# Perceiver layer with a mixture of experts: in the inversion of the routing, one of three one-hot tiles a pair moves from VectorE to ScalarE

## The chip, the cores and the metric

The kernel runs on one NeuronCore of a Trainium2 chip, in one launch. The metric is the device time in microseconds (us), the median of the timed runs. The five engines are TensorE (PE; PEld is its weight load), VectorE (DVE), ScalarE (ACT), GpSimd (POOL) and SyncE (SP). They run their own instruction streams and wait for one another by semaphores. All arrays are float32 unless said otherwise.

## The reference

A residual stream `x` of 64 x 32 tokens, 256 wide, goes through a cross attention, a self attention and a mixture of experts. Only the last one matters here:

```python
def routing(x2d, gate_w):                      # 2048 tokens, 32 experts
    logits = x2d @ gate_w.T
    rw = softmax(logits); scores = sigmoid(logits)
    _, sel = top_k(scores, 4)
    w = take_along_axis(rw, sel, -1)
    return w / w.sum(-1, keepdims=True), sel

x = layernorm(x)
w, sel = routing(x, gate_w)
cw_large = zeros((T, 32)).at[rows, sel].add(w)
cw_small = zeros((T, 16)).at[rows, sel // 2].add(w)
large = moe(x, Wg, Wu, Wd, cw_large)            # silu(x Wg) * (x Wu) * cw, then Wd
small = moe(x, cWg, cWu, cWd, cw_small)         # shared weights of a pair of experts
out = residual + large + 0.05 * small
```

The factor 0.05 is `SMALL_SCALE`; the kernel multiplies the shared `cWd` weights by it once.

## The kernel before

The program has four phases with a barrier of all engines behind each block: queries, cross attention, self attention, and the experts. The experts have two blocks, `phase_route` (L1389 on) and `phase_tiles` (L1653 on).

`phase_route` normalises the 16 tiles of 128 tokens, computes the logits, finds the four best experts of each token, and gives each of the 8192 token-expert assignments a slot, so that each expert's assignments fill whole tiles of 128 rows (`slots`). Meanwhile SyncE loads the experts' weights (`wgu` in four parts, then `wd`) and stores the normalised tokens and their weights as `token_rows`.

Then the slots have to be inverted: the tile stage wants to know, for each tile and each of its 128 rows, which token stands there. The kernel does it by matmuls, in the loop at L1587 on. It runs over NS = 64 steps s, called pairs here: one of the 16 token tiles n and one of the four choices k. For each, VectorE writes three one-hot tiles in bfloat16: `at_place` (L1591: 128 partitions x 128, one where the column is the token's row in its tile), and the two halves of `at_tile`, 128 x 96 each (one where the column is the token's tile): half 0 (L1592) is multiplied by the turn s + 1, half 1 (L1593) by the lane, the token's partition number `part_f`. TensorE (L1647) multiplies `at_place` transposed by both halves, 192 columns, and adds up all 64 in one PSUM bank: `turns` and `lanes`. VectorE then works out the row numbers `from_row` and `to_row` from them (L1602 to L1609), and with the block's end the tile stage begins: GpSimd gathers the rows (L1693).

The one-hot tiles stand in a ring of ONE_HOT = 8. From the ninth pair on VectorE waits for `one_hot_used`, which TensorE increments with each matmul; TensorE waits for `one_hot_ready`, which VectorE increments with half 1. ScalarE takes no part in the loop: behind its last Exp it waits for `wd_loaded` and scales the 16 shared blocks of `wd`, 4096 columns, in one activation (L1489). SyncE closes the block on `rows_stored`, `gu_loaded` and `wd_scaled`.

Before the loop VectorE counts the tiles of each expert, works out the offsets (up to L1573), computes the second half of the routing weights (`weights(1)`) and waits for `pos_mm`, the prefix sums of TensorE, for L1577. The small constants are written by GpSimd (L1454 to L1462) and cast by ScalarE (L1472 to L1476, `consts_cast`).

`phase_tiles` runs over NTILE tiles with gathers, two groups of weight matmuls a tile (L1806, L1824), and scatters, and adds up the four rows of each token at the end.

Of the kernel before, what the change touches and what calls it, by code (L numbers as in the profile page):

```python
# [22 lines left out]
I32 = mybir.dt.int32  # L23
BF16 = mybir.dt.bfloat16
ALU = mybir.AluOpType
ACT = mybir.ActivationFunctionType
AX = mybir.AxisListType.X

P = 128
# [1352 lines left out]
def phase_route(nc, t, X, ident, mv, rstd, ps, wgu, wd, first_tile, end_tile, from_row, to_row, offsets, ends, rows):  # L1382
# [3 lines left out]
    NS = NT * TOP  # L1386
    ONE_HOT = 8
    ctx = ExitStack()
    with ctx:  # L1389
# [18 lines left out]
        part_i, part_f = sb("part_i", [P, 1], I32), sb("part_f", [P, 1])  # L1408
        pad_i, pad_row = sb("pad_i", [P, NTP], I32), sb("pad_row", [P, NTP])
        tile_n, tile_r = sb("tile_n", [P, NE]), sb("tile_r", [P, NE])  # L1410
        base = sb("base", [P, NE])
# [18 lines left out]
        chosen_ready, pos_mm, count_mm = sem("chosen_ready"), sem("pos_mm"), sem("count_mm")  # L1430
        one_hot_ready, one_hot_used, inv_mm = sem("one_hot_ready"), sem("one_hot_used"), sem("inv_mm")
        at_ready, offsets_mm = sem("at_ready"), sem("offsets_mm")
        block = ctx.enter_context(nc.Block())

        @block.sync
        def _(sp):
            sp.dma_start(gate[:, :, :], t["gateT"].rearrange("(c p) e -> p c e", p=P)).then_inc(g_loaded, 16)
            for g in range(NG):
                cols = slice(g * NC * GU_CHUNK // NG, (g + 1) * NC * GU_CHUNK // NG)
                sp.dma_start(wgu[:, cols], t["eGU"][:, cols]).then_inc(gu_loaded, 16)  # L1440
                sp.wait_ge(xn_ready, g + 1)
                sp.dma_start(rows[g * GW:(g + 1) * GW, 0:D].rearrange("(n p) d -> p n d", p=P), xn[:, g * GT:(g + 1) * GT, :]).then_inc(rows_stored, 16)
            sp.dma_start(wd[:, :], t["eWd"]).then_inc(wd_loaded, 16)
            for h in range(2):
                tiles, tokens = slice(h * NT // 2, (h + 1) * NT // 2), slice(h * T // 2, (h + 1) * T // 2)
                sp.wait_ge(weight_ready, h + 1)
                sp.dma_start(rows[tokens, D:XW].rearrange("(n p) e -> p n e", p=P), weight[:, tiles, :]).then_inc(rows_stored, 16)
            sp.wait_ge(rows_stored, 16 * (NG + 2))
            sp.wait_ge(gu_loaded, 16 * NG)
            sp.wait_ge(wd_scaled, 1)  # L1450

        @block.gpsimd
        def _(pool):
# [4 lines left out]
            nc.gpsimd.iota(pad_i[:, :], pattern=[[P, NTP]], base=PAIRS, channel_multiplier=1).then_inc(consts_ready, 1)  # L1458
            nc.gpsimd.iota(part_i[:, :], pattern=[[0, 1]], base=0, channel_multiplier=1).then_inc(consts_ready, 1)
            pool.wait_ge(pool_step, 1)  # L1460

# [4 lines left out]
        def _(act):  # L1466

            for n, tiles in enumerate((slice(0, NT - GT), slice(NT - GT, NT))):
                act.wait_ge(var_ready, n + 1)
                act.activation(std[:, tiles], rstd[:, tiles], ACT.Sqrt).then_inc(std_ready, 1)  # L1470
            act.wait_ge(consts_ready, 5)
            act.activation(ones[:, :], ones_f[:, :], ACT.Copy).then_inc(consts_cast, 1)  # L1472
            act.activation(earlier[:, :], earlier_f[:, :], ACT.Copy).then_inc(consts_cast, 1)
            act.activation(iota_b[:, :], iota_i[:, :], ACT.Copy).then_inc(consts_cast, 1)
            act.activation(part_f[:, :], part_i[:, :], ACT.Copy).then_inc(consts_cast, 1)
            act.activation(pad_row[:, :], pad_i[:, :], ACT.Copy).then_inc(consts_cast, 1)  # L1476
            for g in range(NG):
                bank = g % 2 * 2
# [4 lines left out]
            for h in range(2):  # L1483
                tiles = slice(h * NT // 2, (h + 1) * NT // 2)
                act.wait_ge(shift_ready, h + 1)
                act.activation(expd[:, tiles, :], shifted[:, tiles, :], ACT.Exp).then_inc(exp_ready, 1)
            act.wait_ge(wd_loaded, 16)
            shared = wd[:, :].rearrange("p (c b d) -> p c b d", c=NC, b=3)[:, :, 1, :]
            act.activation(shared, shared, ACT.Copy, scale=SMALL_SCALE).then_inc(wd_scaled, 1)  # L1489

        @block.vector
        def _(dve):
# [54 lines left out]
            for g in range(NG):  # L1547
# [9 lines left out]
            steps.then(v.tensor_scalar(tile_n[:, :], tile_r[:, :], ROUND, ROUND, ALU.add, ALU.subtract))  # L1557
            dve.wait_ge(consts_cast, 5)
            steps.then(v.tensor_tensor_scan(end_tile[:, :], f32(ones[:, 0:NE]), tile_n[:, :], 0.0, ALU.mult, ALU.add))
# [14 lines left out]
                                   op0=ALU.mult, op1=ALU.add).then_inc(at_ready, 1)  # L1574
            weights(1)
            dve.wait_ge(pos_mm, 1)
            steps.then(v.tensor_tensor(slot[:, :, :], ps[:, 0, :].rearrange("p (n e) -> p n e", n=NT),  # L1577
# [9 lines left out]
            for s in range(NS):  # L1587
                n, k, b = s // TOP, s % TOP, s % ONE_HOT
                if s >= ONE_HOT:
                    dve.wait_ge(one_hot_used, s - ONE_HOT + 1)  # L1590
                v.tensor_scalar(at_place[:, b, :], iota_b[:, :], place[:, n, k:k + 1], None, ALU.is_equal)  # L1591
                v.tensor_scalar(at_tile[:, b, 0, :], iota_b[:, 0:NTP], which[:, n, k:k + 1], s + 1.0, ALU.is_equal, ALU.mult)  # L1592
                v.tensor_scalar(at_tile[:, b, 1, :], iota_b[:, 0:NTP], which[:, n, k:k + 1], part_f[:, :],  # L1593
                                ALU.is_equal, ALU.mult).then_inc(one_hot_ready, 1)
# [17 lines left out]
        def _(pe):  # L1612
# [32 lines left out]
            for s in range(NS):  # L1645
                pe.wait_ge(one_hot_ready, s + 1)
                last = nc.tensor.matmul(ps[:, 2, 0:2 * NTP], at_place[:, s % ONE_HOT, :], at_tile[:, s % ONE_HOT].rearrange("p a n -> p (a n)"),  # L1647
# [260 lines left out]
```

## Time and profile before

| | |
|---|---|
| time, median of 3 runs | 1123.89 us (1121.75 to 1124.52) |
| profiled execution: its time, its span | 1119.8 us, 1117.9 us |
| TensorE busy | 1015.8 us, 91% |
| VectorE busy | 651.2 us, 58% |
| ScalarE busy | 494.5 us, 44% |
| GpSimd busy | 389.1 us, 35% |
| mean granted clock of TensorE | 0.948 of full speed |
| inversion: first compare, last matmul | 785.29 us, 819.47 us |
| first gather of the tile stage | 822.93 us |

Times in the profile count from the first instruction. A busy share is an average over all stages; what one stage's instructions are worth is read from the stretch in which they run. A duration is not what an instruction costs its engine where instructions overlap: then the distance from start to start counts. "Idle before" is the engine's idle time ahead of an instruction, with what ended it.

### The profile page before, as it was taken

The numbers are of one execution on the slowest core, as the hardware profiler recorded it, in microseconds if no ns is written. First come the engines' busy times: TensorE is split into PE (matmuls) and PEld (weight loads), VectorE is DVE, ScalarE is ACT, GpSimd is POOL, SyncE is SP. The second block draws the span as 40 slices with busy tenths as digits, with TensorE's granted clock in tenths as the row PEclk, the third lists the DMA queues.
The fourth block names the chain that finished last, engine by engine and source line by source line (L and its number), as shares of the span: only waits on it lengthen the run. The fifth ranks groups of instructions, "written<-read, shape, count | busy, mean of one in ns | idle before, by whom it ended". The sixth has DMA issues, their size and how long they took to land. (4 is left out here: it accounts for less than half of the span.)

```text
span 1117.9 us, 32371 instructions
## 1 busy us (share of the span) xinstructions
PE 1015.8 (91%) x11812; PEld 806.7 (72%) x11812; DVE 651.2 (58%) x1986; ACT 494.5 (44%) x1049; POOL 389.1 (35%) x470
## 2 busy tenths in 40 slices
PE   2699999999999995999999999868569999999997
PEld 2588888888888884788888888767136666666663
DVE  6657777777777777365454554655953333333335
ACT  4566666666666654433332333321114444444440
POOL 1144444444444440240010100000036666666752
PEclk9999999999999997999999999875569999999999
DMA  6032222222222211100000000039313333333675
GB/s 181 5 63 65 58 60 59 61 58 58 59 60 59 60 38 46 46 1 1 1 2 1 0 0 1 1 106 429 152 53 99 100 101 100 99 101 101 197 209 174
DMA packets 90340, 85.72 MB, mean 77 GB/s; under 512 B 44832, under 2 KB 83168, under 8 KB 89632
## 3 DMA queue, kind: packets, MB, share of 16 engines
q1 hardware_dynamic: 80320, 57.74, 17.6%
q0 software_dynamic: 9120, 26.47, 8.2%
q10 hardware_dynamic: 832, 0.59, 0.3%
q8 instruction: 44, 0.72, 0.3%
q14 instruction: 24, 0.20, 0.1%
HBM read 67.79 MB, written 16.97 MB: 76 GB/s over the span
## 5 line engine op out<-in xcount | busy, mean ns | idle before, releaser
L1806 PE MATMUL ps<-wgu,xT_e 128*128 x380 | 160.2, 544 | 0.3 <-issue 0.3
L1756 DVE COPY aT<-ps 128x256 f32<-128x256 f32 x95 | 40.4, 425 | 163.3 <-PE ps L1815 163.3
L1693 POOL DMA_INDIRECT xg<-token_rows,from_row x95 | 92.2, 970 | 107.8 <-POOLq L1389 77.6
L1698 POOL DMA_INDIRECT pair_rows<-y,to_row x95 | 96.7, 1018 | 59.9 <-ACT y L1727 57.5
L671 ACT ACTIVATE probs<-ps,nmax 128x257 f32<-128x257 f32 x256 | 106.8, 474 | 1.9 <-DVE nmax L734 1.9
L1806 PEld LDWEIGHTS ps<-wgu,xT_e 128*128 128x128 f32 x380 | 72.7, 192 | 41.2 <-issue 36.4
L612 POOL TENSOR_TENSOR cl<-craw,ch 128x514 fp32r<-128x514 f32 x64 | 75.9, 1186 | 70.7 <-ACT ch L660 70.6
L1824 PE MATMUL ps<-wd,aT 128*128 x380 | 97.8, 380 | 0.4 <-ACT y L1727 0.4
L734 DVE TENSOR_REDUCE nmax<-ps 128x2 f32<-128x514 f32 x128 | 87.5, 685 | 6.6 <-PE ps L882 6.6
L861 PE MATMUL ps<-ch,wkv_h 128*128 128x258 f32 x256 | 78.1, 305 | 10.8 <-POOL cl L612 3.4
L1300 PE MATMUL ps<-sWo_hi,o_h 128*128 128x256 f32 x256 | 75.3, 294 | 3.9 <-DVE o_l L1166 3.9
L664 ACT ACTIVATE k<-ps,bk 128x257 f32<-128x257 f32 x128 | 61.5, 481 | 28.7 <-PE ps L861 28.7
L1300 PE MATMUL ps<-sWo_hi,o_l 128*128 128x256 f32 x256 | 73.7, 288 | 0.0
L1300 PE MATMUL ps<-sWo_lo,o_h 128*128 128x256 f32 x256 | 73.7, 288 | 0.0
L1719 ACT ACTIVATE silu<-ps 128x224 f32<-128x224 f32 x95 | 34.0, 358 | 89.5 <-PE ps L1806 89.5
L861 PE MATMUL ps<-cl,wkv_h 128*128 128x258 f32 x256 | 73.2, 286 | 0.0
L861 PE MATMUL ps<-ch,wkv_l 128*128 128x258 f32 x256 | 73.2, 286 | 0.0
L870 PE MATMUL ps<-wkv_h,ch 128*128 128x256 f32 x256 | 71.9, 281 | 0.0
L870 PE MATMUL ps<-wkv_l,ch 128*128 128x256 f32 x256 | 71.9, 281 | 0.0
L870 PE MATMUL ps<-wkv_h,cl 128*128 128x256 f32 x256 | 71.9, 281 | 0.0
L882 PE MATMUL ps<-k,q_masked 32*64 32x257 f32 x1024 | 70.3, 388 | 0.0
L1727 ACT ACTIVATE y<-ps,gain 128x256 f32<-128x256 f32 x95 | 45.1, 474 | 56.9 <-DVE mine L1749 53.2
(265 smaller groups left out, 2502.1 us busy)
## 6 DMA issues: line engine op xcount, KB each, us to landing
craw<-in_ctxT SPq DMA_DIRECT2D x64, 257.0 KB, 2.8
wgu<-in_eGU SPq DMA_DIRECT2D x4, 2560.0 KB, 17.5
wd<-in_eWd SPq DMA_DIRECT2D x1, 6144.0 KB, 34.4
wgu<-pair_rows SPq DMA_DIRECT2D x3, 2048.0 KB, 18.8
vl<-vlast_scratch SPq DMA_DIRECT2D x256, 8.0 KB, 1.7
sraw<-in_sWqkv SPq DMA_DIRECT2D x16, 192.0 KB, 2.5
resid<-in_x SPq DMA_DIRECT2D x4, 512.0 KB, 9.8
self_wraw<-in_sWo SPq DMA_DIRECT2D x2, 1024.0 KB, 9.0
```

What stands on the lines that cost most here:

```text
L612: nc.gpsimd.tensor_tensor(cl[:, u, :, 0:NK], craw[:, slot], f32(ch[:, u, :, 0:NK]), ALU.subtract).then_inc(ctx_split, 1)
L664: act.activation(k[:, u, c, :], ps[:, 4 + c, 0:NK], ACT.Identity, bias=bk[:, c:c + 1]).then_inc(k_ready, 1)
L671: act.activation(probs[:, u, r, 0:NK], ps[:, r, 0:NK], ACT.Exp, bias=nmax[:, u, r:r + 1]).then_inc(exp_done, 1)
L734: nc.vector.tensor_reduce(nmax[:, u, 2 * half:2 * half + 2], ps[:, 2 * half:2 * half + 2, 0:NK], AX, ALU.max, negate=True).then_inc(nmax_r ...
L861: last = nc.tensor.matmul(ps[:, 4 + o, 0:KP], w2[i][:, c, o * P:(o + 1) * P], c2[j][:, u, c, :], start=m == 0, stop=m == 3 * DC - 1)
L870: last = nc.tensor.matmul(ps[:, 6, kb * D:(kb + 1) * D], c2[i][:, u, c, kb * P:(kb + 1) * P], w2[j][:, c, D:2 * D], start=m == 0, stop=m = ...
L882: last = nc.tensor.matmul(ps[rows, 2 * c + g // 2, 0:NK], q[dims, u, c].rearrange("p h n -> p (h n)"), k[dims, u, c, :], start=True, stop= ...
L1300: last = nc.tensor.matmul(ps[:, 6 + j // 2, j % 2 * D:(j % 2 + 1) * D], o2[a][:, h, j * P:(j + 1) * P], W["o"][b][:, kv * SG + h, :], star ...
L1693: nc.gpsimd.indirect_dma_start(out=xg[b][:, :], out_offset=None, in_=rows, in_offset=bass.IndirectOffsetOnAxis(ap=from_row[:, i:i + 1], ax ...
L1698: nc.gpsimd.indirect_dma_start(out=pairs, out_offset=bass.IndirectOffsetOnAxis(ap=to_row[:, i:i + 1], axis=0), in_=y[i % NY][:, :], in_off ...
L1806: last = nc.tensor.matmul(ps[:, i % 2, 0:2 * UW], xT[:, i % NW, c * P:(c + 1) * P], wgu[:, bass.ds(at + c * 2 * CW, 2 * UW)], start=c == 0 ...
L1824: last = nc.tensor.matmul(ps[:, 6 + i % 2, 0:D], aT[:, i % 2, c * P:(c + 1) * P], wd[:, bass.ds(at + c * D, D)], start=c == 0, stop=c == 1)
```

## The change

VectorE writes two one-hot tiles a pair instead of three. Half 1 of `at_tile` is now written by ScalarE: half 0, which holds s + 1 or 0, times a per-partition factor `lane_scale[:, s]` = lane / (s + 1). The factors come from an iota (GpSimd), a cast (ScalarE), and a reciprocal and a multiply (VectorE, before L1577). TensorE waits for ScalarE's `lanes_ready` instead of `one_hot_ready`. The ring has 16 buffers. The shared weights are scaled in 8 activations of 2 blocks (512 columns), after lanes 40, 42 to 54; SyncE waits for all eight.

```diff
-    ONE_HOT = 8
+    ONE_HOT = 16
+        turn_i, turn_f, turn_inv = sb("turn_i", [P, NS], I32), sb("turn_f", [P, NS]), sb("turn_inv", [P, NS])
+        lane_scale = sb("lane_scale", [P, NS])
+        lanes_ready, lane_scale_ready = sem("lanes_ready"), sem("lane_scale_ready")
@@ SyncE
-            sp.wait_ge(wd_scaled, 1)
+            sp.wait_ge(wd_scaled, NC // 2)
@@ GpSimd
+            nc.gpsimd.iota(turn_i[:, :], pattern=[[1, NS]], base=1, channel_multiplier=0).then_inc(consts_ready, 1)
@@ ScalarE
-            act.wait_ge(consts_ready, 5)
+            act.wait_ge(consts_ready, 6)
+            act.activation(turn_f[:, :], turn_i[:, :], ACT.Copy).then_inc(consts_cast, 1)
...
-            act.wait_ge(wd_loaded, 16)
             shared = wd[:, :].rearrange("p (c b d) -> p c b d", c=NC, b=3)[:, :, 1, :]
-            act.activation(shared, shared, ACT.Copy, scale=SMALL_SCALE).then_inc(wd_scaled, 1)
+            pieces = NC // 2
+            act.wait_ge(lane_scale_ready, 1)
+            for s in range(NS):
+                b = s % ONE_HOT
+                act.wait_ge(one_hot_ready, s + 1)
+
+                act.activation(at_tile[:, b, 1, :], at_tile[:, b, 0, :], ACT.Copy, scale=lane_scale[:, s:s + 1]).then_inc(lanes_ready, 1)
+                piece, rest_of = divmod(s - 5 * pieces, 2)
+                if rest_of == 0 and 0 <= piece < pieces:
+                    act.wait_ge(wd_loaded, 16)
+                    both = shared[:, 2 * piece:2 * piece + 2, :]
+                    act.activation(both, both, ACT.Copy, scale=SMALL_SCALE).then_inc(wd_scaled, 1)
@@ VectorE
-            dve.wait_ge(consts_cast, 5)
+            dve.wait_ge(consts_cast, 6)
...
             weights(1)
+            steps.then(v.reciprocal(turn_inv[:, :], turn_f[:, :]))
+            v.tensor_scalar(lane_scale[:, :], turn_inv[:, :], part_f[:, :], None, ALU.mult).then_inc(lane_scale_ready, 1)
             dve.wait_ge(pos_mm, 1)
...
                 v.tensor_scalar(at_place[:, b, :], iota_b[:, :], place[:, n, k:k + 1], None, ALU.is_equal)
-                v.tensor_scalar(at_tile[:, b, 0, :], iota_b[:, 0:NTP], which[:, n, k:k + 1], s + 1.0, ALU.is_equal, ALU.mult)
-                v.tensor_scalar(at_tile[:, b, 1, :], iota_b[:, 0:NTP], which[:, n, k:k + 1], part_f[:, :],
+                v.tensor_scalar(at_tile[:, b, 0, :], iota_b[:, 0:NTP], which[:, n, k:k + 1], s + 1.0,
                                 ALU.is_equal, ALU.mult).then_inc(one_hot_ready, 1)
@@ TensorE
-                pe.wait_ge(one_hot_ready, s + 1)
+                pe.wait_ge(lanes_ready, s + 1)
```

## Rows read from the trace of the kernel before

**Rows 1.** The page: the chain that ended last, by line.

```profile
PE ps L1806 13%; PE ps L1824 7%; PE ps L1797 2%; PE ps L1815 2%; DMA wgu<-pair_rows 1%; POOL pair_rows L1698 0%; DMA pair_rows<-y,to_row 0%; DMA xg<-token_rows,from_row 0%; PE ps L1846 0%; SPq L1863 0%; POOL xg L1693 0%; DVE resid L1788 0%;
```

**Rows 2.** Timeline, first pairs; columns: start us, duration us, engine, line, operation, out<-in, count.

```profile
785.29 0.26 DVE L1591 TENSOR_SCALAR at_place<-iota_b,place 128x128 bf16<-128x128 bf16 x1
785.46 0.24 DVE L1592 TENSOR_SCALAR at_tile<-iota_b,which 128x96 bf16<-128x96 bf16 x1
785.61 0.30 DVE L1593 TENSOR_SCALAR at_tile<-iota_b,which,part_f 128x96 bf16<-128x96 bf16 x1
785.83 0.25 DVE L1591 TENSOR_SCALAR at_place<-iota_b,place 128x128 bf16<-128x128 bf16 x1
...
785.97 0.34 PE L1647 MATMUL ps<-at_tile,at_place 128*128 128x192 bf16 x1 [4.46 <-DVE at_tile L1593]
```

**Rows 3.** Groups by line over the loop, 785.2 to 819.4: busy us, mean ns, idle before.

```profile
L1647 PE MATMUL ps<-at_tile,at_place 128*128 128x192 bf16 x63 | 21.5, 341 | 16.3 <-DVE at_tile L1593 16.3
L1593 DVE TENSOR_SCALAR at_tile<-iota_b,which,part_f 128x96 bf16<-128x96 bf16 x64 | 21.1, 329 | 0.0
```

**Rows 4.** Timeline, the loop's end and the first gather.

```profile
819.47 0.34 PE L1647 MATMUL ps<-at_tile,at_place 128*128 128x192 bf16 x1 [0.19 <-DVE at_tile L1593]
819.93 0.26 DVE L1602 TENSOR_SCALAR turn<-ps 128x96 f32<-128x96 f32 x1 [0.27 <-PEq L1651]
...
822.93 1.16 POOL L1693 DMA_INDIRECT xg<-token_rows,from_row  x1 [77.60 <-POOLq L1389]
```

**Rows 5.** Timeline of ScalarE: the scaling of the shared weights.

```profile
794.77 3.62 ACT L1489 ACTIVATE wd<-wd 128x4096 f32<-128x4096 f32 x1 [24.35 <-DMA wd<-in_eWd]
```

**Rows 6.** Timeline of ScalarE: activations back to back, and the first copy behind the constants.

```profile
17.79 2.06 ACT L340 ACTIVATE rounded<-xn,shift,rs 128x256 f32<-128x256 f32 x4
...
199.92 0.83 ACT L671 ACTIVATE probs<-ps,nmax 128x257 f32<-128x257 f32 x2
200.64 0.48 ACT L664 ACTIVATE k<-ps,bk 128x257 f32<-128x257 f32 x1
...
750.37 1.03 ACT L1482 ACTIVATE x<-ps 128x1024 f32<-128x1024 f32 x1 [2.90 <-PE ps L148]
```

**Rows 7.** Groups of ScalarE by form, whole span: busy us, mean ns.

```profile
L1727 ACT ACTIVATE y<-ps,gain 128x256 f32<-128x256 f32 x95 | 45.1, 474 | 56.9 <-DVE mine L1749 53.2 <-PE ps L1824 3.7
...
L1712 ACT ACTIVATE xT_e<-ps 128x256 f32<-128x256 f32 x95 | 36.5, 384 | 36.5 <-PE ps L1797 29.2
...
L340 ACT ACTIVATE rounded<-xn,shift,rs 128x256 f32<-128x256 f32 x16 | 8.2, 588 | 0.0
...
L1476 ACT ACTIVATE pad_row<-pad_i 128x96 f32<-128x96 int32 x1 | 0.3, 266 | 0.0
```

**Rows 8.** Groups of VectorE by form: reciprocals, and 32 columns with and without a pointer.

```profile
L1190 DVE RECIPROCAL prob_inv<-prob_sum 128x16 f32<-128x16 f32 x16 | 4.0, 253 | 0.6
...
L754 DVE RECIPROCAL rs_o<-scale_o 128x1 f32<-128x1 f32 x16 | 2.4, 152 | 0.0
...
L1563 DVE TENSOR_SCALAR begun<-first_tile,part_f 128x32 f32<-128x32 f32 x1 | 0.2, 241 | 0.0
...
L1561 DVE TENSOR_SCALAR base<-first_tile 128x32 f32<-128x32 f32 x1 | 0.2, 181 | 0.0
```

**Rows 9.** Timeline ahead of the loop.

```profile
780.93 0.42 DVE L1545 TENSOR_TENSOR weight<-shift_r,inv_r 128x256 f32<-128x256 f32 x1
...
781.28 0.68 DVE L1577 TENSOR_TENSOR logits<-ps,base 128x512 f32<-128x512 f32 x1
```

**Rows 10.** Windows: length, busy us of PE, PEld, DVE, ACT, POOL, clock, DMA share, GB/s.

```profile
794.70:798.50 3.80, 2.47 (x8) 0.73 (x7) 3.80 (x23) 3.62 (x1) 0.00 (x0) 0.50 0.02 2
```

**Rows 11.** Timeline: sixteen counting matmuls; the tile stage's first group and a later one.

```profile
773.26 3.57 PE L1634 MATMUL ps<-chosen,ones_r 128*128 128x32 f32 x16 [4.53 <-DVE chosen L1532]
...
828.18 3.35 PE L1806 MATMUL ps<-wgu,xT_e 128*128 x4 [0.26 <-issue]
...
856.45 1.50 PE ps L1806 x4
```

## The prediction

> **What bounds the kernel now.** I read the page first: the chain that ended last is TensorE's, with the expert tiles' lines in front [rows 1]. That is the stage behind the one that is changed. The change touches one stage, the inversion of the routing, so I read it as a timeline. From 785.29 us VectorE issues three compares a pair without a pause: `at_place`, `at_tile` half 0, `at_tile` half 1; TensorE's matmul follows the third by 0.06 us [rows 2]. TensorE stands idle 16.3 us in the loop for the third of them, which itself has no idle time before it [rows 3]; VectorE is busy 3.80 of 3.80 us in a window in its middle [rows 10]; ScalarE runs one instruction, the scaling of `wd`, 3.62 us [rows 5]. So **VectorE sets the pace**. Its durations (0.24 to 0.30 us) overlap, so the cost is read from start to start: 0.17 from L1591 to L1592, 0.15 to L1593, and 0.22 from L1593 to the next pair [rows 2], some 0.53 together. The whole loop agrees: between its first matmul at 785.97 and its last at 819.47 are 63 pairs, 0.532 each, so the 64 take 34.0 us [rows 2, 4].
>
> Behind the loop nothing hides it: the last matmul starts at 819.47, VectorE reads its result at 819.93, and GpSimd, idle for 77.6 us, starts the first gather at 822.93 [rows 4]. The tile stage waits for that gather, and all up to the end hangs on it. A microsecond saved in the loop is one saved at the end, as long as no other condition of the block's end is later. The last load, `wd`, is ready at 794.77 [rows 5]; the DMA share from then on is 0.02, so the rows stored for the gathers are out too [rows 10]. So there are 25 us of slack.
>
> **The change part by part.**
>
> *Third compare gone from VectorE.* It carries two pointer scalars. What is left are the 0.16 (0.53 less 0.15 and 0.22) and the 0.15 from start to start, 0.31 a pair, and 64 x 0.31 = 19.8 instead of 34.0 us. That the 0.06 us by which the third interval is longer belongs to the second pointer, and not to the semaphore signal it gives, I take from two 32-column operations that both signal: 241 ns with a pointer, 181 without [rows 8]. If it were the signal, the second compare would inherit it: 0.37 a pair, 23.8 us. The waits on the ring cost nothing seen: the first pair, that has none, takes 0.54 [rows 2], the mean 0.53. I keep 0.31, with 0.37 as its upper end.
>
> *Two operations more on VectorE before the loop.* The reciprocal of 64 columns has no row; 1 column takes 152 ns and 16 take 253 [rows 8], 6.7 ns a column more, so 0.57 for 64; if the growth ended at 16 it would be 0.25. The multiply (32 columns with a pointer take 0.24, 64 about 0.26) adds some 0.2 from start to start. Together this is 0.8 us, between 0.4 and 1.0. Is it covered? The operation behind it waits for `pos_mm`, and VectorE comes to it at 781.28 straight from the last operation of `weights(1)`, which runs from 780.93 for 0.42, with no idle time marked [rows 9]. VectorE is the late one, so the 0.8 is paid in full: the loop starts at 786.1.
>
> *Lanes on ScalarE.* 64 activations of 128x96 with a pointer scale. A 96-column one without pointer takes 266 ns; the pointer adds 90 (474 against 384 at 256 columns): 0.36 each [rows 7]. Back to back they overlap. Four of 588 ns with two pointers take 2.06 us [rows 6, 7], that is 0.491 from start to start, 0.097 less than the duration, and `k` starts 0.72 behind two `probs` that need 0.83, across a wait [rows 6]. So 0.36 - 0.09 = **0.266 us a lane**. The nearest other row, two `probs` in 0.83, gives 0.36 a step at 257 columns, or 0.225 with 161 columns less at the 0.84 ns worked out below; the other end is no overlap, 0.36. I take 0.266, since four in a row with signals of SBUF sources are nearest to it. It is below VectorE's 0.31, so ScalarE follows VectorE, each lane 0.06 us behind its compare.
>
> *`wd` in eight pieces.* Each is 512 columns. 0.266 us at 96 columns and 3.62 at 4096 [rows 5, 7] make 0.84 ns a column, so 0.61 us, and with the overlap 0.52 from start to start; 8 x 0.52 = 4.2 us, which now stands in the stream of the lanes, behind lanes 40, 42 to 54. What queues behind each piece are the lanes, and behind those TensorE and, through the ring, VectorE. The first piece's wait for `wd_loaded` is free: lane 40 is reached at 799.0, four microseconds after 794.77. If the load came later than that, every lane behind it would wait; nothing in the change moves the load.
>
> *The sum.* First compare 786.1; its half 0 ends some 0.16 + 0.25 later, lane 0 starts at 786.6. Lanes 0 to 39 at VectorE's pace: 40 x 0.31 = 12.4, so 799.0. Then ScalarE is the bound: 24 x 0.266 + 8 x 0.52 = 10.5, so it would be free at 809.5; the last lane starts 0.27 earlier and ends at 809.6. Hand-over 0.06, matmul 0.34, hand-over 0.12 [rows 4]: VectorE reads at 810.2 instead of 819.93, **9.7 us earlier**.
>
> *Ring of 16.* During the pieces ScalarE needs 16 x 0.266 + 4.2 = 8.4 us for pairs that VectorE makes in 5.0. It falls 3.4 us back, 11 pairs, and with TensorE's latency 13: under 16. VectorE does not stall, and with 8 it would, without moving the end, since ScalarE's work is the last either way. The ring is costed at nothing.
>
> *TensorE.* Its wait moves from VectorE's signal to ScalarE's. At the 1.2 GHz level that stands in this stage [rows 10], 128 weight columns and 192 streamed ones make 0.11 and 0.16 us; in series 0.27, under 0.31. Sixteen accumulating matmuls in 3.57 us come at 0.21 each (3.57 less one duration, by 15), less than the 0.34 of one matmul here [rows 2, 11], so they do overlap.
>
> *Constants.* One more iota on GpSimd, and one more cast on ScalarE, 64 columns, under the 0.27 us of the 96-column cast [rows 7]. Both lie before the copy at 750.37, ahead of which ScalarE stands idle 2.90 us [rows 6]: nothing. Should that cover be gone, it costs 0.4.
>
> Everything behind 819.93 shifts as it is. Only TensorE's clock need not: the tile stage begins at the 1.2 GHz level and its first group takes 3.35 us, later 1.50 at 2.4 GHz [rows 11]. The clock need not rise at the same point of the work; one group more or less at the low level is 1.85 us less the part already lost, so I allow 1.5 us to either side.
>
> The profiled execution took 1119.8 us at a span of 1117.9, so it comes to 1110.1; it was 4.1 us below the median of the three runs, 1123.89. The same 9.7 off the median gives **1114.2 us**.
>
> **A rule against the change.** The trace's row is the overlap of 0.09 us between activations with SBUF sources [rows 6]. The Trainium skill, page "Advanced Engine Details and Errata", section The Read-Write Bubble, says that on ScalarE and VectorE memory latency is exposed between instructions because the bus is pipelined only inside one. By that lanes would follow one another by their full duration, which is the first rival below; the rows speak for a partial overlap. The skill's page "ScalarE: Activation LUTs", section Rules for kernel authors, puts multiplies on VectorE, not ScalarE. [...]
>
> **The rivals.**
> 1. *Lanes do not overlap* when each waits for a fresh signal: 0.36 a lane and 0.61 a piece. ScalarE is the bound from the start: 786.6 + 64 x 0.36 + 8 x 0.61 = 814.5, a gain of about 5.4, 1118.5 us. For it: no row shows lanes each with a wait. Against: [rows 6]. Chance 0.14.
> 2. *TensorE becomes the bound*, load and matmul in series at 1.2 GHz, 0.10 + 0.34 = 0.44 a pair: 28.2 us from 787.0, so 815.2, a gain of 4.8, 1119.1 us. Against: [rows 11]. Chance 0.08.
> 3. *Slower: the hand-over runs in series.* If a lane were only issued once VectorE had stopped, or VectorE held while ScalarE reads, a pair costs 0.27 + 0.06 + 0.36 + 0.06 = 0.75, 48 us, a loss of 15 and 1139 us. It decides from a period of 0.45 a lane, where the 34.0 us are used up by 64 lanes, 4.2 of pieces and 0.8 of preparation. Against: VectorE had no idle time in the loop, the 3.6 us among them in which ScalarE scaled `wd` [rows 10]. Chance 0.03.
> 4. *The change does not shorten VectorE's pair*, because its pace was set elsewhere: then only the 0.8 is added, 1124.7 us. Against: VectorE busy all the time, TensorE waiting for it [rows 3, 10]. Chance 0.03.
> 5. *The inversion ends earlier but the gain is given back*, by the clock in the tile stage or another wait at the block's end: gain 2 to 4, about 1121 us. Chance 0.06.
> 6. *More than 11 us*, with lanes at 0.225 and the clock rising earlier in the tile stage: about 1112 us. Chance 0.04.
>
> **How the numbers follow.** The forecast has 0.62. The bounds of its terms (0.37 a pair: gain 7.3; lanes at 0.225: 10.2; preparation 0.4 to 1.0; clock 1.5) make it 1111 to 1118, with the runs' own scatter of some 1.5 us 1110 to 1119. To hold 8 in 10 the range takes in rivals 1 and 2: 1110.0 to 1120.5. About 0.3%, 3.4 us, is what can be told from no change. Faster by more: 0.62 + 0.14 + 0.08 + 0.04 and a third of rival 5, 0.90; within: 0.07; slower: rival 3, 0.03.
>
> **What would show it.** Of the changed kernel: VectorE's `at_place` compares 0.31 apart up to the end, with no idle time; lanes of 0.36 us, 0.31 apart before lane 40 and 0.27 apart behind lane 55; pieces of 0.61; VectorE ready about 3.5 us before the last lane; the first gather near 813.2. Lanes over 0.33 apart early on make rival 1, TensorE without idle time rival 2. The forecast is wrong if a wait of VectorE on the ring appears before the pieces, if lane 40 waits for `wd`, or if the loop starts later than 786.5.

## The result and the profile after

| | before | changed |
|---|---|---|
| median | 1123.41 us (4 runs, 1121.75 to 1124.52) | 1111.55 us (4 runs, 1110.84 to 1113.35) |
| profiled execution: its span | 1117.9 us | 1110.1 us |
| ratio, 95% interval | | 0.9902 (0.9882 to 0.9923) |
| the same, second measurement | | 0.9899 (0.9884 to 0.9914) |

The kernel is about 1% faster, and both intervals lie wholly under 1. The interval of the first ratio is a gain of 8.7 to 13.3 us of 1123.41, that of the second 9.7 to 13.0; the forecast was 9.7.

The rows of the changed kernel that answer to [rows 9] and [rows 2] are these, from its timeline (start us, duration us, engine, line, operation):

```profile
781.30 0.42 DVE L1560 TENSOR_TENSOR weight<-shift_r,inv_r 128x256 f32<-128x256 f32 x1
...
781.64 0.54 DVE L1591 RECIPROCAL turn_inv<-turn_f 128x64 f32<-128x64 f32 x1
...
782.22 0.25 DVE L1592 TENSOR_SCALAR lane_scale<-turn_inv,part_f 128x64 f32<-128x64 f32 x1
782.39 0.68 DVE L1594 TENSOR_TENSOR logits<-ps,base 128x512 f32<-128x512 f32 x1
...
786.40 0.25 DVE L1608 TENSOR_SCALAR at_place<-iota_b,place 128x128 bf16<-128x128 bf16 x1
786.57 0.24 DVE L1609 TENSOR_SCALAR at_tile<-iota_b,which 128x96 bf16<-128x96 bf16 x1
786.72 0.25 DVE L1608 TENSOR_SCALAR at_place<-iota_b,place 128x128 bf16<-128x128 bf16 x1
...
806.36 0.25 DVE L1608 TENSOR_SCALAR at_place<-iota_b,place 128x128 bf16<-128x128 bf16 x1
```

The reciprocal and the multiply stand between `weights(1)` and L1594, the old L1577: that operation now starts 1.09 us behind the last one of `weights(1)`, where it was 0.35. They cost 0.74. Then two compares a pair, from 786.40 to the next pair at 786.72; the last pair begins at 806.36.

ScalarE's timeline, where instructions of one line are merged with their count:

```profile
786.91 12.98 ACT L1499 ACTIVATE at_tile<-at_tile,lane_scale 128x96 bf16<-128x96 bf16 x41 [16.12 <-DVE at_tile L1609]
799.79 0.61 ACT L1504 ACTIVATE wd<-wd 128x512 f32<-128x512 f32 x1
```

Forty-one lanes in 12.98 us are 0.315 from start to start: VectorE's pace. They are followed by the first piece, without a wait. The timeline of all engines, during the pieces and at the end, answers to [rows 4]:

```profile
800.85 0.61 ACT L1504 ACTIVATE wd<-wd 128x512 f32<-128x512 f32 x1
...
801.36 0.62 ACT L1499 ACTIVATE at_tile<-at_tile,lane_scale 128x96 bf16<-128x96 bf16 x2
...
801.89 0.61 ACT L1504 ACTIVATE wd<-wd 128x512 f32<-128x512 f32 x1
...
807.66 2.48 ACT L1499 ACTIVATE at_tile<-at_tile,lane_scale 128x96 bf16<-128x96 bf16 x9
...
808.07 2.46 PE L1663 MATMUL ps<-at_tile,at_place 128*128 128x192 bf16 x9 [0.44 <-ACT at_tile L1499]
...
810.66 0.26 DVE L1618 TENSOR_SCALAR turn<-ps 128x96 f32<-128x96 f32 x1 [3.58 <-PEq L1667]
...
813.65 1.16 POOL L1709 DMA_INDIRECT xg<-token_rows,from_row  x1 [67.81 <-POOLq L1389]
```

From piece to piece (800.85 to 801.89) are 1.04 us, two lanes and a piece. Behind the last piece nine lanes take 2.48, so (2.48 - 0.37) / 8 = 0.264 each, and TensorE's nine matmuls 2.46, (2.46 - 0.34) / 8 = 0.265: TensorE follows ScalarE. VectorE reads at 810.66, and the gathers begin at 813.65.

The groups by line from 784 to 830 (busy us, mean ns, idle before, releaser) answer to [rows 3]:

```profile
L1499 ACT ACTIVATE at_tile<-at_tile,lane_scale 128x96 bf16<-128x96 bf16 x64 | 19.8, 368 | 16.1 <-DVE at_tile L1609 16.1
L1663 PE MATMUL ps<-at_tile,at_place 128*128 128x192 bf16 x64 | 19.7, 341 | 8.9 <-ACT at_tile L1499 8.9
L1608 DVE TENSOR_SCALAR at_place<-iota_b,place 128x128 bf16<-128x128 bf16 x64 | 15.9, 249 | 0.0
L1609 DVE TENSOR_SCALAR at_tile<-iota_b,which 128x96 bf16<-128x96 bf16 x64 | 15.6, 243 | 0.0
...
L1504 ACT ACTIVATE wd<-wd 128x512 f32<-128x512 f32 x8 | 4.9, 613 | 0.0
```

VectorE has no idle time before either compare, so the ring never held it. TensorE's idle time fell from 16.3 to 8.9 us, over half of it the one wait ahead of the loop, and ScalarE carries 19.8 + 4.9 us.

Times from the first instruction of the span hide one thing: the route block does not begin at the same point in each trace. So I count from its first instruction, GpSimd's write of `key`. This table is worked out from the first and last starts of the lines in each trace; it carries all that follows.

| trace | block start to first compare | first compare to VectorE's read | block start to first gather | first gather to last scatter | last row load to landing |
|---|---|---|---|---|---|
| before | 41.1 | 34.6 | 78.7 | 277.0 | 6.8 |
| before, second trace | 41.1 | 34.7 | 78.7 | 276.9 | 9.0 |
| changed | 41.8 | 24.3 | 69.1 | 276.8 | 8.3 |
| changed, second trace | 41.8 | 24.3 | 69.1 | 276.7 | 6.6 |
| no scaling of `wd` | 34.3 | 22.6 | 59.9 | 277.5 | 9.0 |
| ring of 8 | 41.8 | 24.3 | 69.1 | 276.8 | 7.1 |
| pieces split | 41.8 | 21.7 | 66.5 | 276.4 | 8.7 |
| pieces split, second trace | 41.8 | 21.7 | 66.5 | 276.4 | 6.6 |
| ring and pieces only | 41.1 | 34.7 | 78.8 | 277.1 | 8.3 |
| lanes twice | 41.8 | 39.2 | 84.1 | 277.7 | 8.7 |
| scaling on GpSimd | 41.8 | 31.4 | 76.2 | 276.6 | 8.4 |
| ring of 2 | 41.8 | 41.0 | 85.9 | 276.8 | 9.0 |
| pieces split, prepared early | 41.1 | 21.7 | 65.8 | 276.8 | 8.9 |
| second pointer | 41.8 | 26.7 | 71.6 | 277.2 | 8.3 |

The first gather comes 9.7 us earlier in both pairs of traces (78.74 to 69.07 before rounding), and nothing behind it but the last loads changes by more than 0.4.

### The profile page after: what moved, and what is told of

Its sections match the earlier page's. It is cut to its first block and busy times, and to the rows that moved or that the text cites. A ratio compares the mean times of both kernels' runs of the same rounds, so it can differ in the third digit from the quotient of the medians.

```text
span 1110.1 us, 32383 instructions
## 1 busy us (share of the span) xinstructions
PE 1014.5 (91%) x11812; PEld 807.3 (73%) x11812; DVE 638.3 (57%) x1924; ACT 514.2 (46%) x1121; POOL 389.3 (35%) x471
## 5 line engine op out<-in xcount | busy, mean ns | idle before, releaser
L677 ACT ACTIVATE pT<-ps 128x512 f32<-128x512 f32 x64 | 38.2, 597 | 69.8 <-PE ps L900 69.8
## 6 DMA issues: line engine op xcount, KB each, us to landing
wd<-in_eWd SPq DMA_DIRECT2D x1, 6144.0 KB, 34.7
```

## The experiments

**The changed kernel again.**

> The changed kernel again, to have its ratio to the kernel before with more rounds and a second trace. My theory (the forecast's mechanism): the whole gain is won in the inversion, the first gather comes 9.3 us earlier, and the rest shifts as it is; the span's 7.8 us in the first pair of traces is short of that only because the last row loads landed 1.6 us later (8.34 against 6.77 us). So the ratio is 0.990 to 0.992, and in this trace the first gather is again at 813.3 to 814.0. Rival: the tile stage gives back about 1.5 us each time, then the difference of the medians stays near 8 us, 0.993.

Median 1112.36 us (5 runs), ratio 0.9899 (0.9884 to 0.9914). First compare to read is 24.3, first gather 69.1 behind the block's start, as in the first trace. Its absolute place, 816.1, is outside the 813.3 to 814.0 that I had written, because the block itself began 2.4 us later: the place was the wrong thing to forecast, the distance the right one. The last row loads took 6.56 instead of 8.34 us; in the chain that ended last (start, duration), the changed kernel first, then its second trace:

```profile
1095.49 8.34 DMA wgu<-pair_rows
```

```profile
1097.81 6.56 DMA wgu<-pair_rows
```

The rival, that the tile stage gives 1.5 us back each time, is out: 276.8 and 276.7 against 277.0.

**The kernel before again.**

> The kernel before as a run of its own, for a second trace. The trace on record took 1119.8 us, less than any of its nine timed runs (1121.57 to 1124.98). Theory: a stage that no part of the change touches was lucky in that trace (the stretch up to the inversion or the last row loads); in this one the inversion again lasts 34.6 us from the first compare to the read of the result, and the stretch ahead of it or behind it is 1 to 4 us longer. Rival: the inversion itself varies, then it lasts 36 us or more here and the change removes more than 9.3 us. The ratio is 1.000.

Median 1122.21 us (11 runs), ratio 0.9998 (0.9981 to 1.0015). The inversion takes 34.65 here and 34.64 there. The span was 1123.0 instead of 1117.9; the block started at 746.8 instead of 744.2, 2.6 us, and the last loads took 2.2 more:

```profile
1107.38 8.99 DMA wgu<-pair_rows
```

So the first trace was short by stretches that the change does not touch. The second traces of the two kernels differ in span by 1123.0 - 1110.6 = 12.4 us: 9.7 to the first gather, 2.4 in the last loads, 0.3 elsewhere.

**Only the ring and the pieces.** The kernel before with

```diff
-    ONE_HOT = 8
+    ONE_HOT = 16
@@ SyncE
-            sp.wait_ge(wd_scaled, 1)
+            sp.wait_ge(wd_scaled, NC // 2)
@@ ScalarE
-            act.activation(shared, shared, ACT.Copy, scale=SMALL_SCALE).then_inc(wd_scaled, 1)
+            for piece in range(NC // 2):
+                both = shared[:, 2 * piece:2 * piece + 2, :]
+                act.activation(both, both, ACT.Copy, scale=SMALL_SCALE).then_inc(wd_scaled, 1)
```

> The kernel before with only the two side parts of the change: the ring of 16, and the scaling of the shared weights in eight pieces one behind another, all three compares staying on VectorE. Theory: neither is on the path, VectorE keeps 0.53 us a pair, the ratio is 0.999 to 1.001; the eight pieces take 4.2 us from about 794.8. Rival (a larger ring alone lets VectorE run ahead): the loop gets shorter.

Ratio 0.9997 (0.9987 to 1.0006), 34.7 us from compare to read. Neither part does anything alone. The pieces cost what was forecast, 4.27 us, here from 797.18 because of the block's later start:

```profile
797.18 4.27 ACT L1491 ACTIVATE wd<-wd 128x512 f32<-128x512 f32 x8 [24.52 <-DMA wd<-in_eWd]
```

**No scaling.** The changed kernel without the eight activations (`wd` keeps its unscaled shared blocks), but still with one wait for the load at lane 40.

```diff
@@ SyncE
-            sp.wait_ge(wd_scaled, NC // 2)
+            sp.wait_ge(wd_scaled, 1)
@@ ScalarE
-                piece, rest_of = divmod(s - 5 * pieces, 2)
-                if rest_of == 0 and 0 <= piece < pieces:
-                    act.wait_ge(wd_loaded, 16)
-                    both = shared[:, 2 * piece:2 * piece + 2, :]
-                    act.activation(both, both, ACT.Copy, scale=SMALL_SCALE).then_inc(wd_scaled, 1)
+                if s == 40:
+                    act.wait_ge(wd_loaded, 16)
+                    act.sem_inc(wd_scaled, 1)
```

> The changed kernel with the scaling of the shared weights left out altogether, so its output is not the reference's. Theory: from lane 40 ScalarE is the bound, 24 lanes of 0.262 and eight pieces of 0.52; without the pieces VectorE is, at 0.318 a pair up to the end: the last lane then starts 0.4 us behind VectorE's last compare, VectorE reads the result at about 807.5 instead of 810.66, 3.1 us earlier. Rival (TensorE or the hand-over is the bound behind lane 40): under 1 us earlier.

Ratio 0.9891 (0.9875 to 0.9906), median 1110.47, 1.9 under the changed kernel's, which the intervals do not tell apart. In the trace 22.6 us pass from compare to read, 1.7 less, not 3.1. The missing part is in ScalarE's timeline:

```profile
787.74 5.44 ACT L1499 ACTIVATE at_tile<-at_tile,lane_scale 128x96 bf16<-128x96 bf16 x17
795.54 6.20 ACT L1499 ACTIVATE at_tile<-at_tile,lane_scale 128x96 bf16<-128x96 bf16 x23 [2.35 <-DMA wd<-in_eWd]
```

The front of the block was 7.5 us shorter in this execution (34.3 instead of 41.8), but the load of `wd` was not, so that ScalarE, behind lane 40, waited 2.35 us for it. That is a sign that the forecast had named (if lane 40 waits for `wd`); it was met by accident, in this trace and not in the changed kernel's. The 23 lanes behind it ran (6.20 - 0.37) / 22 = 0.265 apart and won part of it back. So this trace does not price the pieces; the next does.

**The pieces split.** Four behind lanes 30, 38, 46 and 54, four behind the last lane; `scale_piece`, whose definition is left out here, holds the wait and the activation of one piece.

```diff
-                piece, rest_of = divmod(s - 5 * pieces, 2)
-                if rest_of == 0 and 0 <= piece < pieces:
-                    act.wait_ge(wd_loaded, 16)
-                    both = shared[:, 2 * piece:2 * piece + 2, :]
-                    act.activation(both, both, ACT.Copy, scale=SMALL_SCALE).then_inc(wd_scaled, 1)
+                if 30 <= s <= 54 and (s - 30) % 8 == 0:
+                    scale_piece((s - 30) // 8)
+            for piece in range(4, pieces):
+                scale_piece(piece)
```

> The changed kernel with four of the eight pieces behind lanes 30, 38, 46 and 54 and the other four behind lane 63. Theory: VectorE needs 0.318 a pair and ScalarE 0.262, so 8 pairs leave 0.45 us, nearly a piece of 0.52; ScalarE keeps up, VectorE bounds the loop to the end, and the four last pieces (2.1 us from 807.2) run beside the final matmul and VectorE's row arithmetic, which ends at about 809.4. VectorE reads at 807.6, 3 us earlier than in the changed kernel, so 0.987 to 0.989 of the kernel before. Rival (pieces cost nothing where they are, because something else is last): same as the changed kernel.

ScalarE's timeline, then that of the loop's end:

```profile
804.83 0.61 ACT L1498 ACTIVATE wd<-wd 128x512 f32<-128x512 f32 x1
805.35 2.48 ACT L1505 ACTIVATE at_tile<-at_tile,lane_scale 128x96 bf16<-128x96 bf16 x9
807.73 2.17 ACT L1498 ACTIVATE wd<-wd 128x512 f32<-128x512 f32 x4
```

```profile
808.35 0.26 DVE L1624 TENSOR_SCALAR turn<-ps 128x96 f32<-128x96 f32 x1 [0.98 <-PEq L1673]
...
810.05 0.26 DVE L1631 TENSOR_TENSOR to_row<-row,empty 128x96 int32<-128x96 f32 x1
811.34 1.16 POOL L1715 DMA_INDIRECT xg<-token_rows,from_row  x1 [65.22 <-POOLq L1389]
```

The last lane is out at 807.8, four pieces follow until 809.9, and the row arithmetic ends later still, at 810.3: the pieces cost nothing there. Compare to read is 21.7 us, 2.6 less than in the changed kernel, of the 3 expected. This shows that from lane 40 on ScalarE, pieces included, bounds the changed kernel's loop. The timed runs show less: 1111.79 us, ratio 0.9894 (0.9875 to 0.9913).

> Four pieces inside the lanes and four behind them, a second time. In its first trace VectorE read the result 21.7 us behind the first compare, 2.5 less than in the changed kernel, yet the median was only 0.6 us lower, and the last row loads took 8.7 us against 6.6. Theory: these loads vary from one execution to the next by 2 us whatever the kernel, and the 2.5 us stand: median 2 to 3 us under the changed kernel's 1112.4. Rival: the shorter loop is paid back in the tail each time: median within 1 us of it, and loads over 8 us again.

Median 1110.32 (4 runs), ratio 0.9886 (0.9868 to 0.9903). The trace repeats: 21.7 and 66.5. The last loads took 6.6 us here and 8.7 there, for the same kernel, so the rival's link between a shorter loop and a longer tail is out. Over nine runs of this form the median is 1111.41; against the changed kernel the 2.6 us of the trace are within what the intervals allow, and not shown by them.

**Ring of 8.**

```diff
-    ONE_HOT = 16
+    ONE_HOT = 8
```

> The changed kernel with the ring at 8 again. Theory: ScalarE falls 3.4 us back during the pieces, that is 11 pairs, more than 8, so VectorE waits on the ring, some 1.5 us in all, but ScalarE's work stays the last: the end moves by less than 0.3 us. Rival (the ring of 16 is needed for the gain): the last matmul comes over 1 us later.

Ratio 0.9905 (0.9888 to 0.9921), 24.3 us from compare to read. VectorE waits on the ring 1.6 us in five places, its last compare starts 2.1 later, and it waits that much less for the result at the end, 1.5 instead of 3.6 (waits by engine and line: total us, times, longest):

```profile
DVE at_place L1608 <- PE ps L1663: 1.6, 5, 0.3
DVE turn L1618 <- PEq L1667: 1.5, 1, 1.5
```

The ring of 16 buys nothing as long as ScalarE is last.

**Lanes twice**, to move ScalarE past the break-even. A spare tile for each of the 64 lanes does not fit: with it the allocation of `at_place` needs 4096 bytes a partition and finds 3744. So the spare tiles stand in a ring of 16; its tile and semaphore are left out here.

```diff
+                if s >= 16:
+                    act.wait_ge(spare_done, s - 15)
+                act.activation(spare[:, s % 16, :], at_tile[:, b, 0, :], ACT.Copy, scale=lane_scale[:, s:s + 1]).then_inc(spare_done, 1)
                 act.activation(at_tile[:, b, 1, :], at_tile[:, b, 0, :], ACT.Copy, scale=lane_scale[:, s:s + 1]).then_inc(lanes_ready, 1)
```

> The changed kernel with every lane activation made twice on ScalarE, the first into a spare ring tile. This tests the point from which the forecast said the change turns into a loss: 0.45 us of ScalarE a pair. Theory: ScalarE needs 2 x 0.262 = 0.524 a pair and 4.2 for the pieces, so the last lane ends 38 us behind the first compare, VectorE reads at 38.6, against 24.2 in the changed kernel and 34.6 before; with the 0.8 of preparation 4.7 us over the kernel before, ratio 1.002 to 1.006. Rival (VectorE or TensorE, not ScalarE, is what the end hangs on): less than 32 us from the first compare to the read.

Ratio 1.0065 (1.0042 to 1.0087), median 1130.92: slower than before. That is just over the 1.002 to 1.006 expected. Compare to read is 39.2 against 38.6 expected, and the first gather 84.1 - 78.7, that is 5.3 us before rounding, later than before. The groups by line:

```profile
L1503 ACT ACTIVATE spare<-at_tile,lane_scale 128x96 bf16<-128x96 bf16 x64 | 23.0, 359 | 16.1 <-DVE at_tile L1614 16.1
L1504 ACT ACTIVATE at_tile<-at_tile,lane_scale 128x96 bf16<-128x96 bf16 x64 | 23.0, 359 | 0.0
```

They overlap as single lanes do: 0.53 a pair for two of 359 ns. From 0.53 to the forecast's break-even of 0.45 are 64 x 0.08 = 5.1 us, near the 5.3 of the trace.

**Ring of 2**, `ONE_HOT = 2` in place of 16.

> The changed kernel with a ring of 2, so that the hand-over chain shows. Theory: a slot is free again after compares 0.41, hand-over 0.06, lane 0.36, hand-over 0.06, matmul 0.34, hand-over 0.06, together 1.3 us for two pairs: 0.65 a pair, more than the 0.53 of the kernel before, 41.5 us for 64 and some 1 to 2 for the pieces: VectorE reads 42 to 44 us behind the first compare, against 34.6 before, and the kernel is 8 to 10 us slower than before, 1.007 to 1.009. This is the forecast's slower rival, the hand-over in series, made real by the ring alone. Rival (the lane does not add to the chain because engines overlap): 36 us or less.

Ratio 1.0070 (1.0047 to 1.0094), median 1130.53. Compare to read is 41.0, a little under the 42 to 44 expected. The timeline shows one turn of the ring:

```profile
789.04 0.25 DVE L1608 TENSOR_SCALAR at_place<-iota_b,place 128x128 bf16<-128x128 bf16 x1
789.17 0.69 ACT L1499 ACTIVATE at_tile<-at_tile,lane_scale 128x96 bf16<-128x96 bf16 x2 [0.62 <-DVE at_tile L1609]
...
789.60 0.66 PE L1663 MATMUL ps<-at_tile,at_place 128*128 128x192 bf16 x2 [0.65 <-ACT at_tile L1499]
...
789.98 0.25 DVE L1608 TENSOR_SCALAR at_place<-iota_b,place 128x128 bf16<-128x128 bf16 x1 [0.53 <-PE ps L1663]
```

The next pair's compare can only start when the matmul of the pair before last is through: VectorE's `at_place` starts at 789.98 and 791.23, 1.25 us for two pairs, 0.625 each. I had added up 1.3. With so few buffers the change turns into a loss of 7 us in the trace (85.9 - 78.7): the gain rests on the ring, but 8 are enough of it.

**The scaling on GpSimd**, which is idle.

```diff
+            pool.wait_ge(wd_loaded, 16)
+            nc.gpsimd.tensor_scalar(shared, shared, SMALL_SCALE, None, ALU.mult).then_inc(wd_scaled, 1)
```

in place of the pieces on ScalarE; SyncE waits for one `wd_scaled`.

> The changed kernel with the shared weights scaled by GpSimd, idle at that time, in one multiply of 4096 columns instead of the eight pieces on ScalarE. Theory: without pieces ScalarE keeps pace, and VectorE's 0.318 a pair bound the loop, if GpSimd does not hold VectorE; at 2.3 ns a column (1186 ns for 514 columns elsewhere) it takes 9.5 us from 794.8, so until 804.3, before the loop's end: 2.5 to 3 us earlier than the changed kernel, VectorE reading 21.6 us behind the first compare. Rival: VectorE's compares in bfloat16 and GpSimd share a port pair of the memory and hold each other; then VectorE's starts are over 0.35 apart while GpSimd runs, and the multiply takes over 12 us, so that the block's end waits for it.

Ratio 0.9975 (0.9965 to 0.9986), median 1119.69: 7 us of the gain are gone, in the trace too (first gather at 76.2 instead of 69.1). The timeline:

```profile
795.27 10.62 POOL L1470 TENSOR_SCALAR wd<-wd 128x4096 f32<-128x4096 f32 x1 [48.72 <-DMA wd<-in_eWd]
795.36 10.58 DVE L1604 TENSOR_SCALAR at_place<-iota_b,place 128x128 bf16<-128x128 bf16 x1
...
804.13 1.84 DVE L1605 TENSOR_SCALAR at_tile<-iota_b,which 128x96 bf16<-128x96 bf16 x1
804.28 1.72 DVE L1604 TENSOR_SCALAR at_place<-iota_b,place 128x128 bf16<-128x128 bf16 x1
```

One compare that takes 0.25 us elsewhere lasted 10.58, as long as GpSimd's multiply, and the next two end only with it, at 806.0. The theory, that GpSimd would not hold VectorE, missed; the rival had VectorE slowed, and it was stopped. The Trainium skill, page "SBUF — State Buffer", section Who interferes with whom, says that VectorE in a two-port mode and GpSimd take a shared pair of ports for a whole instruction each, the other one blocking. By that the loop is longer by about the multiply's length; the trace has 31.4 instead of the 21.7 us of the split pieces, 9.7 longer. The trace agrees with the blocking: GpSimd started first, at 795.27, and VectorE stood until it was done. That these compares ran in a two-port mode no run here shows.

**The preparation moved ahead** of VectorE's wait for the counts, with the pieces split.

```diff
+            dve.wait_ge(consts_cast, 6)
+            steps.then(v.reciprocal(turn_inv[:, :], turn_f[:, :]))
+            v.tensor_scalar(lane_scale[:, :], turn_inv[:, :], part_f[:, :], None, ALU.mult).then_inc(lane_scale_ready, 1)
             dve.wait_ge(count_mm, 1)
...
             weights(1)
-            steps.then(v.reciprocal(turn_inv[:, :], turn_f[:, :]))
-            v.tensor_scalar(lane_scale[:, :], turn_inv[:, :], part_f[:, :], None, ALU.mult).then_inc(lane_scale_ready, 1)
```

> Four pieces inside the lanes and four behind them, and besides the reciprocal and the multiply for the lane factors ahead of VectorE's wait for the expert counts, where it stands idle 2.3 us. Theory: their 0.75 us then cost nothing, the first compare comes 41.1 us behind the block's first instruction, as in the kernel before, instead of 41.9; and with the pieces split VectorE reads the result 21.7 us later; first gather 65.7 us behind the block's first instruction (before 78.7, changed kernel 69.1), ratio 0.986 to 0.989. Rival (the two operations were covered already by the wait for the prefix sums): first compare at 41.9 as now.

VectorE's timeline:

```profile
774.72 0.54 DVE L1577 RECIPROCAL turn_inv<-turn_f 128x64 f32<-128x64 f32 x1
775.30 0.25 DVE L1578 TENSOR_SCALAR lane_scale<-turn_inv,part_f 128x64 f32<-128x64 f32 x1
777.07 0.19 DVE L1580 TENSOR_SCALAR tile_r<-ps 128x32 f32<-128x32 f32 x1 [1.51 <-PE ps L1657]
...
781.13 0.42 DVE L1566 TENSOR_TENSOR weight<-shift_r,inv_r 128x256 f32<-128x256 f32 x1
781.48 0.69 DVE L1601 TENSOR_TENSOR logits<-ps,base 128x512 f32<-128x512 f32 x1
```

The two stand in front of a wait that is 1.51 us long instead of 2.26, and L1601 again follows `weights(1)` by 0.35. First compare at 41.1, first gather at 65.8, 3.3 us ahead of the changed kernel, 13.0 ahead of the kernel before. Median 1110.15 (6 runs), ratio 0.9885 (0.9859 to 0.9912). By the trace this is the best form; by the timed runs it isn't told apart from the changed kernel.

**A second pointer** on the first compare.

```diff
-                v.tensor_scalar(at_place[:, b, :], iota_b[:, :], place[:, n, k:k + 1], None, ALU.is_equal)
+                v.tensor_scalar(at_place[:, b, :], iota_b[:, :], place[:, n, k:k + 1], ones_f[:, 0:1], ALU.is_equal, ALU.mult)
```

> The changed kernel with a second pointer scalar, a column of ones, and a multiply on the compare that writes at_place, which gives no signal; the result is the same. Theory: what made the third compare 0.06 us dearer was its second pointer, so at_place goes from 249 to about 310 ns and a pair from 0.317 to 0.378; 64 pairs need 24.2 instead of 20.3, VectorE becomes the bound again and reads 25.6 us behind the first compare instead of 24.2. Rival (it was the signal, or the operation count): at_place keeps its 249 ns, a pair its 0.317.

```profile
L1608 DVE TENSOR_SCALAR at_place<-iota_b,place,ones_rf 128x128 bf16<-128x128 bf16 x64 | 20.1, 315 | 0.0
L1609 DVE TENSOR_SCALAR at_tile<-iota_b,which 128x96 bf16<-128x96 bf16 x64 | 15.9, 248 | 0.0
```

`at_place` goes from 249 to 315 ns, and from its first start (789.3) to its last (813.0) are 23.7 us for 63 pairs, 0.376. So the price comes with the pointer and its multiply, not with the signal, which this compare does not give. The multiply alone is not it: half 0 multiplies by a number and takes 0.24 us, without the signal in the kernel before [rows 2] and with it in the changed one, where half 1 with its pointer took 0.30. The end I had missed: 26.7 instead of 25.6 from compare to read. I had let ScalarE catch up by the end; it falls back 8.4 - 16 x 0.376 = 2.4 us during the pieces and has eight lanes to win back 0.11 each. The ratio, 0.9911 (0.9878 to 0.9944), is too wide for this difference.

## Why the prediction was right

- **Who sets the pace, and what a compare costs.** 0.31 a pair was forecast; first to last `at_place`, 786.40 to 806.36, are 0.317. That durations overlap and starts count was the step on which the rest hangs: the third compare's busy time of 21.1 us [rows 3] would have promised half as much again as the 13.8 us that left.
- **The second pointer** as the reason for the third compare's 0.06: shown by the last experiment, 0.066 more in duration and 0.059 in pace, and by half 0, which took over the signal and stayed at 0.24.
- **Two operations more, not covered:** 0.8 forecast, 0.74 measured; moved ahead, they are free. The reciprocal of 64 columns took 0.54 where 0.57 was drawn from 1 and 16 columns.
- **Lanes:** 0.266 forecast, 0.264 measured. The rule set against it, of latency exposed between instructions (the Trainium skill, page "Advanced Engine Details and Errata", section The Read-Write Bubble), would have them follow by their full 0.37. That a lane costs more than its 96 columns, 0.08 us at the 0.84 ns a column of the prediction, is seen; but 0.10 us of it overlap where ScalarE has lanes waiting. With a fresh signal for each, before lane 40, they followed 0.315 apart, VectorE's pace and still less than 0.37, so rival 1 is out.
- **Pieces:** 0.52 each, in the path from lane 40: splitting them gave 2.6 us.
- **Ring, TensorE, constants at nothing:** the ring by the ring of 8; TensorE by 0.265 from matmul to matmul, which puts out rival 2; the constants since block start to first compare grew by 0.73 (41.09 to 41.82), the two operations and nothing else. Rival 4 fell with VectorE's pace, and rival 5 with the tile stage's 276.8.
- **The sum.** From first compare to read 24.1 (786.1 to 810.2) forecast, 24.3 measured; to the first gather 9.7 and 9.7.
- **Rival 3** did not come, and its point of decision of 0.45 fits: with 0.53 a lane, or with a ring of 2, the same change is a loss of 5 to 7 us by the trace.

What missed: the forecast of 1114.2 us stands 2.6 over the median of 1111.55 and 1.8 over the second one's 1112.36. The medians' gains are 11.9 and 11.2 us, the mechanism's and the trace's 9.7; the 9.7 lie in one interval of the ratio and at the edge of the other. No trace shows a further saving, so where the other 1.5 to 2.2 us come from stays open, and that they are scatter is argued, not shown. The time came out where rival 6 had put it, at about 1112, but its causes did not come: lanes were 0.264 apart and not 0.225, and first gather to last scatter moved by 0.1 to 0.2. That the first pair of spans differs by only 7.8 is chance as well: in that trace of the kernel before the last row loads were 1.6 faster and the block began 0.4 earlier.

The term for TensorE's clock was too wide, 1.5 us to either side. What the range needed it for is the scatter of parts that the change does not touch, which was sized at 1.5 us and is larger: the last loads land 6.6 to 9.0 us behind their issue whatever the kernel, and the block's start lies between 744.2 and 747.4.

Three sums of the prediction are off, none of them the forecast's. Rival 1's 814.5 is the end of the last lane; with the hand-overs and the matmul VectorE reads at 815.0, a gain of 4.9 and not 5.4. Rival 2's is 4.6 by the same step, not 4.8. And 24 lanes at 0.225 instead of 0.266 are 1.0 less, so the upper bound is 10.7, not 10.2.

## What to carry to other kernels

Price a stream of small instructions from start to start, and look for what a removed operand costs as well as a removed instruction; then ask which engine's whole load is the next bound, side work included, since here ScalarE's side work of 4.2 us took back 2.6 of what VectorE gave. An idle engine is not always free: GpSimd's multiply stopped the engine that sets the pace and took back 7 us. Count a stage from its own first instruction when two traces are compared, and trace both kernels twice.

## What the runs showed of the hardware that I had not expected

GpSimd's multiply of 4096 float32 columns held one bfloat16 compare of VectorE for its whole 10.6 us, and the compares behind it.

In one execution the block's front was 7.5 us shorter. The windows (length, then busy us of PE, PEld, DVE, ACT, POOL, then clock, DMA share, GB/s) of that run, without scaling, are these, from 6 and from about 9 us into the block:

```profile
751.40:753.90 2.50, 2.50 (x14) 2.50 (x13) 1.95 (x7) 1.69 (x2) 0.00 (x0) 0.50 1.16 336
754.00:764.00 10.00, 8.33 (x76) 8.22 (x75) 5.97 (x38) 4.34 (x6) 0.00 (x0) 1.00 1.00 408
```

The same of the changed kernel's second trace:

```profile
753.00:755.50 2.50, 2.50 (x14) 2.50 (x12) 2.01 (x7) 1.63 (x2) 0.00 (x0) 0.50 1.11 328
756.00:766.00 10.00, 10.00 (x49) 10.00 (x50) 2.92 (x19) 2.08 (x3) 0.00 (x0) 0.50 1.00 406
```

The granted clock was 1.00 (2.4 GHz) in the one and 0.50 (1.2 GHz) in the other; in all other traces it was as in the second. Ahead of it TensorE did the same in both: nothing in the block's first 3 us, 1.9 and 1.8 us of work in the next 3, then work without a pause at 0.50. One difference is seen earlier: in the 3 us that begin 6 us before the block the clock was 0.85 in the one trace and 0.68 to 0.75 in all others. The code of this stretch is the same. What decides between the two levels there was not tried; 7.5 us of 1110 hang on it. It may come with the kernel before too: two of its timed runs, 1115.72 and 1115.17 us, lie 7 and 8 us under the medians of their series, at a mean clock of 0.955 where its others have 0.941 to 0.948, but neither left a trace.
